# A scan chain with its state in 128 columns, and expert weights split inside the attention before

**Trace summary.** How to read it: one execution, slowest core, us unless ns; L and a number is a source line. 1 busy time by engine, 2 the same in 40 slices (tenths; PEclk the granted TensorE clock), 3 DMA queues, 4 the chain that set the end, 5 groups by cost and what they waited for, 6 DMA issues and landing times. The chain is left out here.

```text
span 1994.9 us, 35648 instructions
## 1 busy us (share of the span) xinstructions
PE 1500.4 (75%) x13740; PEld 1117.2 (56%) x13740; DVE 1375.3 (69%) x2930; ACT 1074.7 (54%) x1862; POOL 315.6 (16%) x396
## 2 busy tenths in 40 slices
PE   5899993954499849599998504888059599998596
PEld 5888992954366627464445503877047454445274
DVE  6988984798457545649994676776465559993466
ACT  7988992322545326347985425555000438894365
POOL 0000000002567210120000102776000220000100
PEclk9999995876558759698997656999578789997598
DMA  4111001000000010000000333111100000000100
GB/s 128 37 49 33 2 1 44 1 4 1 1 1 1 7 30 1 9 1 1 2 2 5 104 96 110 55 57 52 65 13 0 10 1 2 2 2 4 30 1 32
DMA packets 44499, 49.78 MB, mean 25 GB/s; under 512 B 11000, under 2 KB 37334, under 8 KB 44332
## 3 DMA queue, kind: packets, MB, share of 16 engines
q1 hardware_dynamic: 38354, 32.61, 5.8%
q0 software_dynamic: 3840, 9.18, 1.5%
q10 hardware_dynamic: 2138, 5.72, 1.2%
HBM read 38.32 MB, written 9.19 MB: 24 GB/s over the span
## 5 line engine op out<-in xcount | busy, mean ns | idle before, releaser
L1879 DVE TENSOR_REDUCE att_max<-banks 104x1 f32<-104x512 f32 (+1 forms) x480 | 296.0, 682 | 15.4 <-PE banks L1794 11.3
L1914 ACT ACTIVATE att_p<-banks 104x514 f32<-104x514 f32 (+1 forms) x480 | 261.8, 599 | 35.6 <-PE banks L1837 25.5
L332 PE MATMUL banks<-tok_wT,feature_halves 128*128 128x192 f16 x2592 | 228.0, 248 | 23.4 <-DVE feature_halves L358 12.3
L332 PEld LDWEIGHTS banks<-tok_wT,feature_halves 128*128 128x128 f16 x2592 | 216.0, 99 | 32.4 <-DVE feature_halves L358 18.1
L1853 PE MATMUL banks<-att_p,att_v 104*32 104x257 f32 (+1 forms) x1920 | 163.1, 413 | 0.6
L1837 PE MATMUL banks<-att_q,att_kT 64*104 64x257 f16 (+1 forms) x960 | 156.2, 307 | 2.6 <-ACT att_p L1914 2.5
L1794 PE MATMUL banks<-att_kT,att_q 64*104 64x512 f16 (+1 forms) x480 | 127.7, 428 | 10.1 <-POOL att_last_keys L1764 8.0
L358 DVE TENSOR_TENSOR feature_halves<-features,feature_halves 128x2048 f16<-128x2048 f32 x54 | 123.3, 2284 | 5.5 <-ACT feature_halves L455 5.5
L1837 PEld LDWEIGHTS banks<-att_q,att_kT 64*104 64x104 f16 (+1 forms) x960 | 61.8, 124 | 107.7 <-ACT att_p L1914 80.4
L455 ACT CAST feature_halves<-features 128x2048 f16<-128x2048 f32 x54 | 102.2, 1893 | 9.9 <-PE banks L332 9.1
L2664 DVE COPY expert_w<-expert_weights 128x1536 f32 x80 | 72.3, 907 | 9.3 <-DVE slot_y L2690 7.3
(11 more groups left out here) (462 smaller groups left out, 3525.4 us busy)
## 6 DMA issues: line engine op xcount, KB each, us to landing
tok_w<-in_L_tok_W_dram ACTq DMA_DIRECT2D x4, 1152.0 KB, 7.3
moe_w_in<-in_L_ffn_w_dram SPq DMA_DIRECT2D x8, 576.0 KB, 5.8
expert_y<-expert_out SPq DMA_DIRECT2D x6, 513.0 KB
moe_w_in<-in_L_ffn_w_dram SPq DMA_DIRECT2D x8, 384.0 KB, 3.6
moe_w_in<-in_L_ffn_w_dram SPq DMA_DIRECT2D x16, 192.0 KB, 4.6
raw<-in_x_dram SPq DMA_DIRECT2D x2, 1152.0 KB, 5.3
token_rows<-moe_rows SPq DMA_DIRECT2D x6, 342.0 KB
raw<-in_x_dram SPq DMA_DIRECT2D x2, 896.0 KB, 15.1
```

What stands on the lines that cost most here:

```text
L332: ins = pe.matmul(c.bank[t // 2][:, (t % 2) * D:(t % 2 + 1) * D], fh[:, s, q, z, t * 128:(t + 1) * 128], wT[:, y, k, 6 * q + wf, :], start ...
L1879: dve.reduce_max(mx[0:qn, n // NS % 2, 2 * gi + e, k:k + 1], bank_of(unit)[0:qn, 0:ROW], X).then_inc(maxed, 1)
L1914: act.activation(p[0:kn, n % 4, :, :], c.pair[2 + n % 2][0:kn, :].rearrange("p (e q) -> p e q", e=2)[:, :, 0:HALF], ACT.Exp, scale=scale). ...
```

**Old kernel.**

- time of three runs: 1969.68, 1972.85, 1983.47 us
- profiled execution: its own time, span of the trace: 1996.65 us, 1994.9 us
- mean granted TensorE clock of that execution: 0.82
- mixer_bc block (first and last instruction): 480.0 to 526.6 us
- chain block: 526.9 to about 678 us
- attention of the same layer as the experts: about 900 to 1080 us
- moe_dispatch, first issue to last instruction: 1107.8 to 1218.2 us
- moe_experts, first gather to about the last slot: 1219.3 to 1392 us

**Reference program.**

```python
def step(carry, inp):                       # mixer: 6 heads, state 8 x 64 in z and in xs
    z, xs = carry
    bu = Bt[..., :, None] * ut[..., None, :]
    z = s * (z - d * a * xs + d * bu)
    xs = xs + d * z
    y = jnp.einsum('bhn,bhnp->bhp', Ct, xs)
    return ((z, xs), y)
...
gated = (y + D_skip[None, None, :, None] * u) * jax.nn.silu(gate)
...
topw, topi = jax.lax.top_k(probs, K)        # mixture of experts: K = 2 of E = 8
topw = topw / jnp.sum(topw, axis=-1, keepdims=True)
for e in range(E):
    h = jax.nn.gelu(xm @ w1[e] + b1[e], approximate=False)   # 192 -> 768
    y = h @ w2[e] + b2[e]                                    # 768 -> 192
    out = out + combine[:, e:e + 1] * y
```

**Patch.** In the chain, a row of the state keeps 128 columns (a pair of heads) in place of 384. The chunk's own part is added by six matmuls in column tiles of 32 rows in place of two wide ones; y of the old state takes one matmul of 171 columns in place of three of 57, for which the copies in `mixer_bc` place C apart by pairs of heads (24 copies for 5) in a buffer that GpSimd zeroes first (96 rows of 4 x 8 x 3 x 57 float32). GpSimd builds the transition in one pass for three, and takes over the gate multiply from VectorE. D_skip is loaded one block earlier. In the attention before the experts, GpSimd scales and splits the expert weights, 16 matrices of 128 x 1152 one after the other, with two buffers, and SyncE loads them and stores the halves in DRAM. `moe_dispatch` only loads the halves; its stores of the token rows now stand behind these loads in SyncE's order. `moe_experts` has eight gather buffers for four, and issues gather n + 6 ahead of scatter n.

```diff
-    parts.append(("heads", (p // 16)[:, None] == np.arange(SH)[None]))
+    parts.append(("odd", (p // 16)[:, None] % 2 == np.arange(2)[None]))
     q = np.arange(96)
-    swap = np.zeros((128, 96))
-    swap[q, (q // 16) * 16 + (1 - (q // 8) % 2) * 8 + q % 8] = 1
-    parts.append(("swap", swap))
+    parts.append(("same", ((p // 16)[:, None] == (q // 16)[None]) & ((p % 8)[:, None] == (q % 8)[None])))
...
+            pool.memset(acT[0:96].rearrange("p b s k t -> p (b s k t)"), 0.0).then_inc(zeroed, 1)
+            pool.wait_ge(zeroed, 1)
...
-                    act.copy(acT[:, cols], ps[0:96]).then_inc(acd, 1)
+                    for b, ch, m, at in started(n):
+                        for g in range(3):
+                            rows = slice(32 * g, 32 * g + 32)
+                            act.copy(acT[rows, b, ch - 1:ch - 1 + m, g, :],
+                                     ps[rows, at * L:(at + m) * L].rearrange("p (a t) -> p a t", a=m)).then_inc(acd, 1)
...
+            def gate(n):
+                bc_ = steps[n][2]
+                o = sg[:, :, bc_ * L:(bc_ + 1) * L]
+                pool.wait_ge(y_used, n + 1)
+                pool.tensor_tensor(o, yd[:, n % 2, :, :], o, ALU.mult).then_inc(gated, 1)
+                pool.wait_ge(gated, n + 1)
...
-                    for z, m in ((0, c.const("ident", 96)[:, 0:96]), (1, c.const("swap", 96))):
-                        pool.tensor_tensor(tq[:, z, :], m, de[:, z, bc_:bc_ + 1].broadcast_to((96, 96)),
-                                           ALU.mult).then_inc(tm_parts, 1)
-                    pool.wait_ge(tm_parts, 2 * n + 2)
-                    pool.tensor_tensor(tm[:, n % 2, :], tq[:, 0, :], tq[:, 1, :], ALU.add
+                    pool.tensor_tensor(tm[:, n % 2, :].rearrange("p (h z m) -> p h z m", z=2, m=ST),
+                                       c.const("same", 96).rearrange("p (h z m) -> p h z m", z=2, m=ST),
+                                       de[:, :, bc_].unsqueeze(1).unsqueeze(3).broadcast_to((96, SH, 2, ST)), ALU.mult
                                        ).then_inc(tm_ready, 1)
                     pool.wait_ge(tm_ready, n + 1)
+                if n >= 2:
+                    gate(n - 2)
+            for n in (N - 2, N - 1):
+                gate(n)
...
                     if n < last:
                         pe.wait_ge(tm_ready, n + 1)
                         pe.matmul(send, tm[:, n % 2, :], old, start=True, stop=False, skip_group_check=True)
-                    for k in range(3):
-                        pe.matmul(ybank[:, k * L:(k + 1) * L], old[:, k * 128:(k + 1) * 128], acT[:, cols],
-                                  start=(k == 0), stop=False, skip_group_check=True)
+                    pe.matmul(ybank[:, 0:3 * L], old, acT[0:96, b, ch - 1, :, :].rearrange("p k t -> p (k t)"),
+                              start=True, stop=False, skip_group_check=True)
                 if n + 1 < N:
                     c_times_b(n + 1)
                 pe.wait_ge(u_low, n + 1)
                 if n < last:
-                    pe.matmul(send, half.wh[0:K, wc], u[0:K, n % 2, :], start=(ch == 0), stop=False,
-                              skip_group_check=True)
-                    pe.matmul(send, half.wl[0:K, wc], u[0:K, n % 2, :], start=False, stop=True,
-                              skip_group_check=True).then_inc(s_done, 1)
+                    for z, w in enumerate((half.wh, half.wl)):
+                        for j in range(3):
+                            at = bc_ * 96 + 32 * j
+                            ins = pe.matmul(send[32 * j:32 * j + 32, :], w[0:K, at:at + 32], u[0:K, n % 2, j * 128:(j + 1) * 128],
+                                            start=(ch == z == 0), stop=(z == 1), skip_group_check=True)
+                    ins.then_inc(s_done, 1)
                 pe.wait_ge(wt_high, 2 * (n + 1))
...
-                    dve.tensor_tensor(state[:, b, ch % 2, :].rearrange("p (h d) -> p h d", h=SH),
-                                      c.bank[6 + n % 2][0:96, 0:DIN].rearrange("p (h d) -> p h d", h=SH),
-                                      c.const("heads", 96).unsqueeze(2).broadcast_to((96, SH, SP)), ALU.mult
+                    dve.tensor_tensor(state[:, b, ch % 2, :].rearrange("p (e d) -> p e d", e=2),
+                                      c.bank[6 + n % 2][0:96, 0:2 * SP].rearrange("p (e d) -> p e d", e=2),
+                                      c.const("odd", 96).unsqueeze(2).broadcast_to((96, 2, SP)), ALU.mult
...
-                own.wait()
+                if n >= 2:
+                    dve.wait_ge(gated, n - 1)
                 dve.tensor_tensor(yd[:, n % 2, :, :], c.bank[4 + n % 2][:, 0:3 * L].rearrange("p (k t) -> p k t", k=3),
                                   vT[:, :, bc_ * L:(bc_ + 1) * L], ALU.add).then_inc(y_used, 1)
-                if n:
-                    dve.wait_ge(y_used, n)
-                    gate(n - 1)
-            dve.wait_ge(y_used, N)
-            gate(N - 1)
...
+        def store(n):
+            w, e = self.matrices[n]
+            sp.wait_ge(self.low, n + 1)
+            for z in range(2):
+                if w == 0:
+                    dst = c.w1_halves[e, z].rearrange("r n -> (r n)").rearrange("(p n) -> p n", p=128)
+                else:
+                    dst = c.w2_halves[:, e, z, :]
+                sp.dma_start(dst, self.w_halves[:, n % 2, z, :]).then_inc(self.stored[n % 2], 16)
+
+        N = len(self.matrices)
+        for n, (w, e) in enumerate(self.matrices):
+            if n >= 2:
+                sp.wait_ge(self.low, n - 1)
+            if w == 0:
+                src = c.ins["L0_ffn_w1"][e].rearrange("r n -> (r n)").rearrange("(p n) -> p n", p=128)
+                sp.dma_start(self.w_in[:, n % 2, :], src).then_inc(self.loaded[n % 2], 16)
+            else:
+                sp.dma_start(self.w_in[:, n % 2, :].rearrange("p (f n) -> p f n", f=NF),
+                             c.ins["L0_ffn_w2"][e].rearrange("(f p) n -> p f n", p=128)).then_inc(self.loaded[n % 2], 16)
+            if n == 1:
+                sp.dma_start(self.b_in[:, :], c.ins["L0_ffn_b1"]).then_inc(self.b_loaded, 16)
+            if n:
+                store(n - 1)
+        store(N - 1)
...
+    def split(self, pool):
+        N = len(self.matrices)
+        for n in range(N + 1):
+            if n < N:
+                pool.wait_ge(self.loaded[n % 2], 16 * (n // 2 + 1))
+                if n >= 2:
+                    pool.wait_ge(self.stored[n % 2], 32 * (n // 2))
+                w, high, low = self.w_in[:, n % 2, :], self.w_halves[:, n % 2, 0, :], self.w_halves[:, n % 2, 1, :]
+            else:
+                pool.wait_ge(self.b_loaded, 16)
+                w, high, low = self.b_in[:, :], self.b_halves[:, 0, :], self.b_halves[:, 1, :]
+            pool.tensor_scalar(w, w, W_SCALE, None, ALU.mult).then_inc(self.scaled, 1)
+            pool.wait_ge(self.scaled, n + 1)
+            pool.tensor_copy(high, w).then_inc(self.high, 1)
+            pool.wait_ge(self.high, n + 1)
+            pool.tensor_tensor(low, w, high, ALU.subtract).then_inc(self.low, 1)
...
+                for k, z in ((0, 0), (2, 1)):
+                    sp.dma_start(w1s[:, :, k * FF:(k + 1) * FF], c.w1_halves[:, z, 0:128, :].rearrange("e p n -> p e n")
+                                 ).then_inc(w_in, 16)
+                for k, p, z in ((1, 0, 0), (1, 64, 1), (3, 0, 0)):
+                    sp.dma_start(w1s[p:p + 64, :, k * FF:(k + 1) * FF],
+                                 c.w1_halves[:, z, 128:D, :].rearrange("e p n -> p e n")).then_inc(w_in, 16)
+                sp.dma_start(w2s[:, :, 0:W2], c.w2_halves.rearrange("p e z n -> p e (z n)")).then_inc(w_in, 16)
                 for e in range(E):
-                    s = e % 2
-                    if e == 2:
-                        sp.wait_ge(zero, 3)
-                        view = c.token_rows.rearrange("(i p) d -> p i d", p=TT)
-                        for k in range(G3):
-                            sp.wait_ge(high, 2 * k + 2)
-                            sp.wait_ge(low, k + 1)
-                            sp.dma_start(view[:, 3 * k:3 * k + 3, :], rows[0:TT, 3 * k:3 * k + 3, :]).then_inc(rows_out, 16)
-                    if e >= 2:
-                        sp.wait_ge(w_low, 4 * (e - 1))
-                        sp.wait_ge(w_high, 4 * (e - 1))
-                    else:
-                        sp.wait_ge(b_set, 1)
-                    w1 = c.ins["L0_ffn_w1"][e]
-                    sp.dma_start(w1f[:, s, 0, :], w1[0:128, :]).then_inc(w_in[s][0], 16)
-                    for p in (0, 64):
-                        sp.dma_start(w1f[p:p + 64, s, 1, :], w1[128:D, :]).then_inc(w_in[s][0], 16)
-                    sp.dma_start(w2f[:, s, :, :], c.ins["L0_ffn_w2"][e].rearrange("(f p) n -> p f n", p=128)
-                                 ).then_inc(w_in[s][1], 16)
-                    for p in (64, 96):
```

(118 more changed lines are left out.)

108 lines of the change are left out of this document (41 added, 67 removed).

**Predicted.** TensorE at half clock, then the ScalarE and VectorE loop, bound the chain; the weight split bound the dispatch, gather waits slowed the experts. 12 + 40 + 13 - 5 = 60 us less, 1913 us; predicted 1915 us, range 1888 to 1945.

**After the run.** Run time went down by 3.2%.

The changed kernel took 1914.99 us (1914.04 to 1920.63) against 1978.16 us (1969.68 to 1989.12) of the kernel before, run in turn on the same chip: a ratio of 0.9684, with a 95% interval from 0.9626 to 0.9741, or 63 us less.

The account below looks back on a forecast made before the run.

Parts of the forecast that it names:

- the loop of ScalarE and VectorE: Chain at full clock: casts, scalings and VectorE work, together 3.30 us a step, untouched, the floor the chain falls to.
- the clock that was to rise in it: Chain: TensorE sets the pace at half clock until about 611 us, later a step takes 3.3 us at full clock.
- 5 us lost in the attention: Attention: 16 splits on idle GpSimd, an estimated 110 us inside a longer stretch; 5 us allowed for VectorE meeting it.
- the split of the expert weights left the dispatch: Dispatch: tables ready at 1172.8 us, block ends at 1218.2 us, only the weight split between; net 40 us less.
- 13 MB of loads and stores: Dispatch: 11 MB of loads and 2 MB of token rows take 47 us, may hold the tables back a few us.
- TensorE's step at half clock: Chain: cheaper transition and C times the state, about 1.8 us less per 5.23 us step over some 12 steps.
- a clock that stays low longer: Chain: with the 24 copies of C, part of what cuts the 20 us gain to a net 12 us.
- 12 slow steps of 5.23 us: Chain: some 12 steps at half clock, each about 1.8 us shorter, within a gain of 20 us.
- 24 copies in place of 5: Stage before the chain: copies of C cost 5 us of the chain's 20 us gain.
- waits for gathered rows: Experts: TensorE waits 25 us beyond the first wait, partly hidden; gathers six ahead give 13 us less.
- just under that: Experts: GpSimd, two indirect DMAs of 1.5 us with gaps, lies just under the undisturbed slot time of 3.7 us.
- the case for a slower kernel: Attention: splits outlast it or lock VectorE out at every pass, 80 us, for 1993 us; chance 0.03 slower.

Follow-up runs that it names:

- the mixer's part alone: The kernel before with only the mixer's changes, its expert layer left old: 1974.3 us, ratio 0.9962.
- the split added: The changed kernel with four gather buffers and gather n + 4 issued behind scatter n, as before: 1930.0 us, ratio 0.9757.

**Why the prediction was right, and where it was right by luck.**

The forecast was 1915 us with a range from 1888 to 1945, and 1914.99 us was measured. The direction, the order of the parts and the main cause were right. Two steps failed: the loop of ScalarE and VectorE as the only floor of the chain, and the clock that was to rise in it. Some sizes were off in opposite directions, and the forecast took its 60 us off the 1973 us of the first three runs, while the kernel before then took 1978 us and lost 63. So the exact hit is partly luck. Parts, forecast against timed (with the kernel before at 1980.5, the mixer's part alone at 1974.3, the split added at 1930.0 and the early gathers added at 1915.0 us): 12 against 6, 40 against 44, 13 against 15, and 5 us lost in the attention against nothing found. The sum of 60 us less stands against 63 us timed, or 65 by adding up these parts, which were not all timed together.

**Main cause: the split of the expert weights left the dispatch.** The forecast had the block end 45 us behind the finished slot tables with nothing but the split of weights between, and took 40 us off; it is 44 us. Before, the slot tables were ready at 1172.8 us and the last split on VectorE ended at 1218.2 us; after, 1.2 us lie between the tables and the first gather, and dispatch takes 68.1 us for 111.5. Two kernels that differ only in where the weights are split (and in their layout), timed together on one chip, took 1974.3 and 1930.0 us.

**What stood against it in the dispatch.** The forecast had 13 MB of loads and stores take 47 us and hold the tables back by a few us. From 1090 to 1143 us they took 53 us, and the tables are ready 66.9 us into the dispatch (1088.9 to 1155.75) where it had been 65.0 (1107.8 to 1172.8): 1.9 us lost. But that small number is two larger ones. VectorE waited 11.85 us for the stores of token rows, which drain last, behind the weights, at 145 GB/s. And it was ready for them 10 us sooner, because in the kernel before ScalarE did the high parts of two experts ahead of the router's exponential. The forecast overlooked this; a row of VectorE's timeline before shows the wait:

```profile
1147.66 0.30 DVE L2418 TENSOR_REDUCE router_max<-router_probs 114x18 f32<-114x144 f32 x1 [8.76 <-ACT router_probs L2358]
```

The exponential came 39.5 us into the dispatch before and comes 29.4 us into it now. With the stores of token rows on ScalarE's queue the wait for them was gone, but ScalarE was held for 18.3 us, the dispatch took 74.4 us for 68.1, and the kernel took 1920.2 us.

**The chain: its step near the forecast, the mechanism only in part.** The forecast had TensorE's step at half clock fall by 1.8 us, and said that the chain then meets the loop of ScalarE and VectorE, 3.30 us by the sum of five operations, as its only floor. By its own figures TensorE would still take 3.43 us (5.23 less 1.8), more than that loop, so at half clock the loop could not have been what stops it. The step fell from 5.23 to 3.31 us. In the changed kernel the loop is indeed closed without a gap. But without ScalarE's three scalings, 0.81 us of that loop, the step at half clock stayed at 3.31 us and VectorE waited for TensorE instead: TensorE at half clock takes 3.31 us by itself. The two limits lie within 0.02 us of each other (the old chain's step at full clock, where the loop stops it, is 3.32 us) by coincidence, and shortening the loop alone left the step where it was. Of TensorE's terms, the transition took 0.63 us (forecast 0.5) and C times the state 0.78 (0.6). The chunk's own part, for which the forecast had no gain, fell from 0.88 us to 0.40 us (598.04 to 598.44), since the three matmuls of 32 rows overlap, and that made up the difference. In the kernel before it was (timeline of TensorE):

```profile
603.93 0.56 PE L1295 MATMUL banks<-u_halves,B_end_high 121*96 121x384 f16 x1
604.28 0.53 PE L1297 MATMUL banks<-u_halves,B_end_low 121*96 121x384 f16 x1
```

**The clock.** The forecast took 3 us off for a clock that stays low longer in the new chain, but still let it rise there. In the first trace before the change it rose from 0.50 to 1.00 at about 612 us, after 60 us at 20.00 busy of 20; in four of the traces with the new chain it stays at 0.50 to the chain's end (in the one without the scalings it rises at about 646 us). The cost is small here, as the new step at 0.50 (3.31 us) equals the old one at 1.00 (3.32 us). What the forecast mis-sized is how long the old chain runs at half clock: it counted 12 slow steps of 5.23 us, as in the first trace, and two other traces with the old chain have 8. Each us that the old chain runs at half clock costs 0.36 us, and in a second profile of the kernel before the rise came 19 us earlier and the chain took 7.4 us less. That brings the gain of the mixer's part between traces from 20 us to 13 or 14; the executions timed gave 6 (7.5 by the ratio). Whether a still earlier rise in the fastest timed executions makes up the rest stays open; their mean granted clock, up to 0.835 against 0.822 in the slowest, fits it but doesn't show it.

**The stage ahead of the chain.** Forecast as 5 us more for 24 copies in place of 5. The chain starts 5.2 us later after the change (536.7 for 531.5 us), but 1.7 us of that was there before this stage began: from GpSimd's first memory set of the stage to the chain's first product it takes 55.0 us for 51.5, which is 3.5 us more, and the same 3.4 to 3.5 us divides all five traces with the new chain from the three with the old. ScalarE spends 8.75 us on the copies, from 502.94 us on, where the five took from 502.35 to 505.35 us.

**The gathers.** Forecast as 13 us from waits for gathered rows, it is 15 us: with the old gathers put back into the changed kernel it took 1930.0 us, and TensorE waited 30.9 us for gathered rows again. A slot takes 3.76 us now (39 of them between the first and the last scatter, 1170.3 to 1317.0) where it took 4.21. GpSimd was forecast to lie just under that; it is busy for 95.7 of 147 us there and waits 28.7 us for its own scatters, without harm to TensorE, which waits 0.2 us for gathered rows.

**The attention.** Forecast as 5 us lost and, in the case for a slower kernel, 80 us. The stretch before the dispatch, with the attention in it, is 0.5 us longer (428.8 for 428.3, and a second trace before the change has 429.0), though GpSimd is busy 97.54 of 100 us from 880 to 980 us. The splits end at 988 us, long before the dispatch at 1088.9, so they don't outlast the attention either. These are the groups of GpSimd and VectorE in the attention (busy us, mean ns | idle before, releaser), VectorE's after and, in the second fence, before:

```profile
L2258 POOL TENSOR_SCALAR expert_w_in<-expert_w_in 128x1152 f32<-128x1152 f32 x16 | 50.0, 3125 | 2.8 <-DMA expert_w_in<-in_L_ffn_w_dram 2.8
L2262 POOL TENSOR_TENSOR expert_w_halves<-expert_w_in,expert_w_halves 128x1152 f16<-128x1152 f32 x16 | 38.0, 2373 | 1.4
L2260 POOL CAST expert_w_halves<-expert_w_in 128x1152 f16<-128x1152 f32 x16 | 18.3, 1142 | 1.1
...
L1900 DVE TENSOR_REDUCE att_max<-banks 104x1 f32<-104x512 f32 x192 | 119.0, 682 | 7.7 <-PE banks L1815 5.8
```

```profile
L1879 DVE TENSOR_REDUCE att_max<-banks 104x1 f32<-104x512 f32 x192 | 119.0, 682 | 6.9 <-PE banks L1794 5.2
```

The splits of the 16 matrices take 106 us in all (forecast 110), and the reductions take 682 ns beside them as without them; they read PSUM. The Trainium skill, SBUF — State Buffer, section "Who interferes with whom", says that VectorE and GpSimd exclude each other only over a shared pair of ports, which a reduction on this chip never takes; by that rule the splits cost these reductions nothing, and the trace agrees.

**What to carry to other kernels.**

Work on an input that depends on nothing can be moved out of a serial stage into any earlier one whose bottleneck doesn't need the idle engine; look at what the busy engine there reads before fearing the overlap. When the wait at the end of a stage goes away, look for the next one in line: here it was a small transfer behind the big ones, and giving it another queue only moved the wait to the engine that issues it. Before a limit read off at one clock is carried to another, take the suspected loop apart once: two limits within 0.02 us of each other can't be told apart by the step they give. And look at more than one execution before counting what a clock costs: here three traces of the same chain code had 12, 8 and 8 slow steps.

**What was not expected of the hardware.**

- A transfer can hold the engine that issues it. While the 11 MB of weights moved, SyncE took 21.97 us (1100.59 to 1122.6) to issue eight loads of 96 KB, and a store of 342 KB issued on ScalarE's queue held it for 8.7 us, four of them for 18.3 us. Behind the weights the six stores took SyncE 11.45 us, some 2 us each, close to the 2.4 us that one moves in at 145 GB/s (an estimate from these numbers).
- The token rows, 114 partitions wide, drain at a DMA share of 0.41 and 145 GB/s whether they follow the weights or not (0.40 and 132 GB/s in the kernel before); the loads of weights reach 1.02 and 413 GB/s in a stretch of 5 us. The Trainium skill, DMA: Bandwidth & Descriptors, section "Why a DMA increments its semaphore by 16 and not by 1", says that a transfer is spread over the largest number of engines up to 16 that divides the slowest dimension of both its sides; for 114 rows that is 6 of 16, or an estimated share of 0.38, close to what the rows show. No run here tried another width.
- With TensorE shown busy for 79.98 of 80 us (560 to 640 us), the granted clock stayed at 0.50 in the new chain, and it rose at two different times (about 60 and 81 us after the chain's first product) in two executions of the same old chain.
- Three float16 matmuls of 128 columns into different column tiles of 32 rows took 0.29 us together at half clock, by the profile's modelled ends, where one of 384 columns took 0.56 us.
